# A mixture-of-experts block: where the bias is added, how the dispatch table travels, how the projections are grouped, and how the tail is put together

**Trace summary.** How to read it: one execution, slowest core, us unless ns; L and a number is a source line. 1 busy time by engine, 2 the same in 40 slices (tenths; PEclk the granted TensorE clock), 3 DMA queues, 4 the chain that set the end, 5 groups by cost and what they waited for, 6 DMA issues and landing times.

```text
span 84.1 us, 1330 instructions; the slowest of 8 cores (81.5 to 84.1 us)
## 1 busy us (share of the span) xinstructions
PE 71.8 (85%) x400; PEld 36.2 (43%) x400; DVE 44.9 (53%) x175; ACT 31.9 (38%) x80; POOL 32.9 (39%) x58
## 2 busy tenths in 40 slices
PE   0039999976679999999697899999999999999980
PEld 0015766965448333363251334435244243452770
DVE  5598635426882978359516332735708438458010
ACT  6005523432120335653637024706636255055210
POOL 6156000220600260023635999999659930000000
PEclk9999999999999999999999999999999999999997
DMA  0312994810000000295997049699800000010002
GB/s 9 124 23 67 205 195 85 191 33 8 0 0 0 0 0 16 56 179 118 254 228 173 16 131 151 100 246 211 166 0 0 8 0 0 0 62 0 0 0 62
DMA packets 8295, 6.56 MB, mean 78 GB/s; under 512 B 3424, under 2 KB 6240, under 8 KB 8288
## 3 DMA queue, kind: packets, MB, share of 16 engines
q1 hardware_dynamic: 8288, 6.47, 36.5%
HBM read 6.14 MB, written 0.33 MB: 77 GB/s over the span
## 4 chain that ended last, share of the span: by engine, by line
PE 63%; DMA 15%; DVE 9%; SPq 3%; POOL 3%; issue 2%; ACT 1%; DVEq 0%; POOLq 0%
PE bank L818 14%; PE bank L853 13%; PE bank L826 12%; DMA disp<-dispatch 11%; PE bank L690 7%; SPq L277 3%; DMA xs<-in_x 3%; PE bank L823 2%; DMA dispatch<-dT 2%; PE bank L872 2%; PE bank L717 2%; PE bank L705 2%; POOL xd L345 2%; DVE stats L492 1%; DVE tn L519 1%
## 5 line engine op out<-in xcount | busy, mean ns | idle before, releaser
L651 DVE TENSOR_TENSOR g_buf<-s_buf,bank 128x512 f32<-128x512 f32 x32 | 22.0, 688 | 20.9 <-ACT s_buf L447 19.5
L818 PE MATMUL bank<-xst,w_in 64*128 64x512 f32 x64 | 32.6, 643 | 0.0
L447 ACT ACTIVATE s_buf<-bank 128x512 f32<-128x512 f32 x32 | 19.1, 597 | 22.9 <-PE bank L818 22.7
L826 PE MATMUL bank<-xd,w_in 64*128 64x512 f32 x52 | 23.5, 605 | 0.8 <-POOL xd L345 0.8
L345 POOL TENSOR_TENSOR xd<-xst,disp 128x512 f32<-128x512 f32 x13 | 16.3, 1271 | 10.7 <-DMA disp<-dispatch 9.1
L818 PEld LDWEIGHTS bank<-xst,w_in 64*128 64x128 f32 x64 | 11.9, 199 | 11.4 <-issue 11.1
L853 PE MATMUL bank<-g_buf,w 128*64 128x512 f32 x48 | 11.6, 605 | 0.0
L826 PEld LDWEIGHTS bank<-xd,w_in 64*128 64x128 f32 x52 | 8.7, 186 | 5.1 <-issue 2.8
L823 PE MATMUL bank<-xst,w_in 64*128 64x512 f32 x12 | 8.2, 816 | 0.0
L705 PE MATMUL bank<-ident,xn 128*128 128x128 f32 x4 | 1.8, 461 | 5.6 <-DVE xn L552 5.6
L853 PEld LDWEIGHTS bank<-g_buf,w 128*64 128x64 f32 x48 | 2.9, 136 | 8.0 <-DVE g_buf L651 4.5
(11 more groups left out here) (122 smaller groups left out, 87.7 us busy)
## 6 DMA issues: line engine op xcount, KB each, us to landing
disp<-dispatch SPq DMA_DIRECT2D x4, 384.0 KB, 9.4
w_in<-in_L_ffn_w SPq DMA_DIRECT2D x4, 256.0 KB, 6.8
disp<-dispatch SPq DMA_DIRECT2D x8, 128.0 KB, 3.3
disp<-dispatch SPq DMA_DIRECT2D x2, 512.0 KB, 8.9
w<-in_L_ffn_w SPq DMA_DIRECT2D x1, 512.0 KB, 6.8
disp<-dispatch SPq DMA_DIRECT2D x2, 256.0 KB, 6.3
xs<-in_x SPq DMA_DIRECT2D x2, 128.0 KB, 2.1
out<-o_buf SPq DMA_DIRECT2D x1, 128.0 KB, 1.7
```

Of the source, the lines that this page charges most:

```text
L447: nc.scalar.activation(s_buf[:, done % S_BUFS, :], ps_h1[done % TRIPLE][:, :], ACT.Silu).then_inc(silu_done, 1)
L651: nc.vector.tensor_tensor(g_buf[:, n % G_BUFS, e, :], s_buf[:, done % S_BUFS, :], ps_h2[done % TRIPLE][:, :], ALU.mult).then_inc(hidden_ma ...
L818: nc.tensor.matmul(ps_h1[done % TRIPLE][:, :], w_in[halves[1 - e], k, e, :], xst[halves[1 - e], q, :], start=True, stop=True).then_inc(h1_ ...
L826: nc.tensor.matmul(ps_h2[done % TRIPLE][:, :], w_in[own, k, e, :], xd[own, (scaled(n) - 1) % XD_BUFS, :], start=True, stop=True).then_inc( ...
```

**Starting point.**

| what | value |
|---|---|
| time, median of 3 runs | 84.78 us (84.64 to 85.4) |
| the profiled execution's own time | 85.95 us |
| its span on the slowest core, core 1 | 84.1 us |
| spans of the 8 cores | 81.5 to 84.1 us |
| PE busy | 71.8 us, 85% of the span |
| DVE, ACT, POOL busy | 44.9, 31.9, 32.9 us |
| PE share of the chain that ended last | 63% |
| DMA share of that chain | 15%, of it `disp<-dispatch` 11% |
| one pass of an expand matmul in the steady part (chain, 56.50 us) | 0.42 us |
| ACT copy out of PSUM, 128x512 / 128x128 (timeline, 78.52 / 81.33 us) | 0.60 / 0.28 us |
| one POOL multiply of 128x512 (`xd`) | 1271 ns |
| PE busy from 50 to 78 us | 28.00 of 28.00 us |

**Reference program.**

```python
x = x + y * x                      # y: a gate per channel from a matrix square root of the covariance
t = _to_tokens(x)                  # 256 tokens an image, 64 channels
n = _ln_t(t)
logits = n @ gate_w + gate_b       # 16 experts
top_probs, top_idx = top_k(softmax(logits), 2)
top_probs = top_probs / sum(top_probs)
dispatch = sum(one_hot(top_idx, 16) * top_probs, axis=-2)
h1 = einsum('bsd,edh->bseh', n, w1)
h2 = einsum('bsd,edh->bseh', n, w2)
expert_out = einsum('bseh,eho->bseo', silu(h1) * h2, w3)
t = t + einsum('bseo,bse->bso', expert_out, dispatch)
```

**Patch.**

- The gate bias is no longer put into PSUM by a matmul of ones; VectorE adds it as it copies the logits out. The first pair's logits wait for each half of the tokens by itself.
- The table has a new layout, (pair, expert parity, step, token), is written by a DMA that ScalarE issues behind its own copy, and is read by one DMA for both halves of the partitions. Steps 3 to 7 of the first pair each have a DMA of their own; the plain steps' part is read after the second pair's first two.
- GpSimd multiplies steps 8 and 9 before it weighs the plain steps' outputs, and steps 10 to 13 stand earlier among the rest.
- `g_buf` has 8 buffers, not 6. The second pair is run as four steps of `expand`, then four of `project`.
- The last step is projected like the others. ScalarE copies the accumulator in two halves, TensorE turns each, and VectorE adds the residual as it copies the result out.

```diff
@@ -23,14 +23,14 @@
 TRIPLE = 3
-G_BUFS = 6
+G_BUFS = 8
 S_BUFS = 4
...
 TOKEN_PARTS = ((slice(0, 3), slice(3, 4)), (slice(0, J),))
-DISPATCH_PARTS = ((slice(3, 4), slice(4, 5), slice(5, EP), slice(0, PLAIN)), (slice(0, 1), slice(1, 2), slice(2, 4), slice(4, EP)))
+DISPATCH_PARTS = (tuple(slice(k, k + 1) for k in range(PLAIN, EP)) + (slice(0, PLAIN),), (slice(0, 1), slice(1, 2), slice(2, 4), slice(4, EP)))
@@ -64,8 +64,8 @@
-    dispatch = nc.dram_tensor("dispatch", (PAIRS, E, J, P), F32, kind="Internal").ap()
-    dispatch_v = dispatch.rearrange("n (k two) j p -> two n k (j p)", two=2)
+    dispatch = nc.dram_tensor("dispatch", (PAIRS, 2, EP, J, P), F32, kind="Internal").ap()
+    dispatch_v = dispatch.rearrange("n two k j p -> n two (k j p)")
@@ -143,7 +143,8 @@
         first = sb("first", [P, PAIRS, 2, J, E])
-        dtok = sb("dtok", [P, PAIRS, E, J])
+        dtok = sb("dtok", [P, PAIRS, 2, EP, J])
         dT = sb("dT", [E * J, PAIRS, P])
@@ -188,10 +189,10 @@
         dispatch_out = sems("dispatch_out", PAIRS)
-        disp_in = [[sems(f"disp_in{q}_{i}_", 2) for i in range(len(DISPATCH_PARTS[q]))] for q in range(PAIRS)]
+        disp_in = [sems(f"disp_in{q}_", len(DISPATCH_PARTS[q])) for q in range(PAIRS)]
         h1_made, h2_made, silu_done, hidden_made, xd_made = sem("h1_made"), sem("h2_made"), sem("silu_done"), sem("hidden_made"), sem("xd_made")
         y_made, y_kept, weighed, summed = sem("y_made"), sem("y_kept"), sem("weighed"), sem("summed")
-        projected, acc_kept, acc_T, last_left, last_right = sem("projected"), sem("acc_kept"), sem("acc_T"), sem("last_left"), sem("last_right")
+        projected, acc_kept, acc_left, acc_right, acc_T, last_left, last_right = sem("projected"), sem("acc_kept"), sem("acc_left"), sem("acc_right"), sem("acc_T"), sem("last_left"), sem("last_right")
         o_half, o_made, o_left, o_right = sem("o_half"), sem("o_made"), sem("o_left"), sem("o_right")
@@ -264,22 +265,18 @@
-            def write_table(q):
-                sp.wait_ge(dT_kept, q + 1)
-                sp.dma_start(dispatch[q].rearrange("e j p -> (e j) p"), dT[:, q, :]).then_inc(dispatch_out[q], 16)
             def read_table(q, parts):
...
                     own = DISPATCH_PARTS[q][i]
-                    for two in range(2):
-                        sp.dma_start(disp[halves[two], q, own, :], dispatch_v[two, q, own, :].partition_broadcast(HALF)).then_inc(disp_in[q][i][two], 16)
-            write_table(0)
-            read_table(0, (0, 1, 2, 3))
-            write_table(1)
-            read_table(1, (0, 1, 2, 3))
+                    k = own.stop - own.start
+                    sp.dma_start(disp[:, q, own, :].rearrange("p k t -> p (k t)"), dispatch_v[q, :, own.start * TOK:own.stop * TOK].unsqueeze(1).broadcast_to([2, HALF, k * TOK])).then_inc(disp_in[q][i], 16)
+            read_table(0, range(EP - PLAIN))
+            read_table(1, (0, 1))
+            read_table(0, (EP - PLAIN,))
+            read_table(1, (2, 3))
             sp.wait_ge(o_made, 1)
@@ -325,13 +322,13 @@
                 pool.wait_ge(first_weighed, 2 * (c + 1))
-                nc.gpsimd.tensor_tensor(dtok[:, c].rearrange("p e j -> p j e"), first[:, c, 0], first[:, c, 1], ALU.add).then_inc(dispatch_made, 1)
+                nc.gpsimd.tensor_tensor(dtok[:, c].rearrange("p two k j -> p j k two"), first[:, c, 0].rearrange("p j (k two) -> p j k two", two=2),
+                                        first[:, c, 1].rearrange("p j (k two) -> p j k two", two=2), ALU.add).then_inc(dispatch_made, 1)
...
                     if k == own.start:
-                        for two in range(2):
-                            pool.wait_ge(arrived[two], 16)
+                        pool.wait_ge(arrived, 16)
@@ -363,21 +360,22 @@
                 scale(n)
+            scale(8)
+            scale(9)
             weigh(0)
             weigh(1)
+            scale(10)
             add(1)
-            scale(8)
-            scale(9)
             weigh(2)
+            scale(11)
             add(2)
-            scale(10)
-            scale(11)
             scale(12)
+            scale(13)
...
             nc.gpsimd.tensor_tensor(acc[:, 0, :], acc[:, 0, :], y_buf[:, 0, :], ALU.add).then_inc(summed, 1)
-            for n in range(13, STEPS):
+            for n in range(14, STEPS):
                 scale(n)
@@ -433,6 +431,8 @@
                 nc.scalar.activation(dT[:, q, :], dispatch_psum, ACT.Copy).then_inc(dT_kept, 1)
+                act.wait_ge(dT_kept, q + 1)
+                act.dma_start(dispatch[q].rearrange("two k j p -> (two k j) p"), dT[:, q, :]).then_inc(dispatch_out[q], 16)
@@ -466,13 +466,12 @@
                 silu(n)
-                if n == 9:
+                if n == 11:
                     act.wait_ge(projected, scaled(EP - 1))
                     nc.scalar.activation(acc[:, 0, :], acc_psum[0][:, :], ACT.Copy).then_inc(acc_kept, 1)
-            act.wait_ge(projected, scaled(STEPS - 2))
-            nc.scalar.activation(acc[:, 1, :], acc_psum[1][:, :], ACT.Copy).then_inc(acc_kept, 1)
-            act.wait_ge(last_left, 1)
-            nc.scalar.activation(o_buf[:, 1, 0:J * C // 2], ps_last[0][:, 0:J * C // 2], ACT.Copy).then_inc(o_left, 1)
+            act.wait_ge(projected, scaled(STEPS - 1))
+            for own, kept in zip(columns, (acc_left, acc_right)):
+                nc.scalar.activation(acc[:, 1, own], acc_psum[1][:, own], ACT.Copy).then_inc(kept, 1)
@@ -612,11 +611,15 @@
                 dve.wait_ge(logits_made, c + 1)
+                dve.wait_ge(gb_in, 16)
                 if c == 0:
                     for i in range(2):
-                        last = nc.vector.tensor_copy(lg[:, c, i::2, :], bank[6 + i][:, 0:J // 2 * E].rearrange("p (j e) -> p j e", e=E))
+                        last = nc.vector.tensor_tensor(lg[:, c, i::2, :], bank[6 + i][:, 0:J // 2 * E].rearrange("p (j e) -> p j e", e=E),
+                                                       gb[:].unsqueeze(1).broadcast_to([P, J // 2, E]), ALU.add)
                 else:
-                    last = nc.vector.tensor_copy(lg[:, c], bank[7][:, 0:J * E].rearrange("p (j e) -> p j e", e=E))
+                    last = nc.vector.tensor_tensor(lg[:, c], bank[7][:, 0:J * E].rearrange("p (j e) -> p j e", e=E),
+                                                   gb[:].unsqueeze(1).broadcast_to([P, J, E]), ALU.add)
                 last.then_inc(logits_kept, 1)
@@ -677,11 +680,13 @@
                     hidden(n, e)
-                if n == 13:
+                if n == 14:
                     finish_first(0)
                     finish_first(1)
-            dve.wait_ge(last_right, 1)
-            nc.vector.tensor_copy(o_buf[:, 1, J * C // 2:], ps_last[1][:, 0:J * C // 2]).then_inc(o_right, 1)
+            for i, (turned, done) in enumerate(((last_left, o_left), (last_right, o_right))):
+                own = slice(i * J // 2 * C, (i + 1) * J // 2 * C)
+                dve.wait_ge(turned, 1)
+                nc.vector.tensor_tensor(o_buf[:, 1, own], ps_last[i][:, 0:J // 2 * C], xs[:, 1, own], ALU.add).then_inc(done, 1)
@@ -780,34 +785,24 @@
                     pe.wait_ge(gw_in[h], 16)
-                pe.wait_ge(gb_in, 16)
                 if c == 0:
...
                     pe.wait_ge(pooled_kept, PAIRS)
-                    pe.wait_ge(xst_left, 1)
-                    pe.wait_ge(xst_right, 1)
                 else:
...
                     pe.wait_ge(xst_kept, 1)
-                if c == 0:
-                    for h, part in enumerate(halves):
-                        first_row = slice(part.start, part.start + 1)
-                        nc.tensor.matmul(bank[6 + h][:, 0:J // 2 * E], ones[first_row, :], gb[first_row, :].unsqueeze(1).broadcast_to([1, J // 2, E]),
-                                         start=True, stop=False)
-                    for j in range(J):
-                        part = halves[j % 2]
-                        last = nc.tensor.matmul(logits_psum(c, j), xst[part, c, j * P:(j + 1) * P], gw[part, :], start=False, stop=(j >= J // 2))
-                else:
-                    nc.tensor.matmul(bank[7][:, 0:J * E], ones[0:1, :], gb[0:1, :].unsqueeze(1).broadcast_to([1, J, E]), start=True, stop=False)
-                    for j in range(J):
-                        last = nc.tensor.matmul(logits_psum(c, j), xst[0:HALF, c, j * P:(j + 1) * P], gw[0:HALF, :], start=False, stop=(j == J - 1))
+                for j in range(J):
+                    if c == 0 and j % 2 == 0:
+                        pe.wait_ge((xst_left, xst_right)[j // 2], 1)
+                    part = halves[j % 2] if c == 0 else halves[0]
+                    last = nc.tensor.matmul(logits_psum(c, j), xst[part, c, j * P:(j + 1) * P], gw[part, :], start=True, stop=True)
                 last.then_inc(logits_made, 1)
...
                 pe.wait_ge(logits_kept, q + 1)
-                nc.tensor.transpose(dispatch_psum, dtok[:, q, :, :].rearrange("p e j -> p (e j)"), ident[:]).then_inc(dispatch_T, 1)
```

(46 more changed lines are left out.)

**Forecast.** The prediction took TensorE to bound the kernel from the first logits to the tail, with one visible break at the table's return from DRAM. Terms of 0.9, 0.8, 0.7 and 0.8 us summed to 3.2, less a little: 81.8 us, range 80.8 to 83.2.

**Effect.** The edit cost 66.4% of the run time.

| | before | after |
|---|---|---|
| time, median (runs of one comparison) | 85.09 us (84.64 to 85.5, 4 runs) | 141.47 us (141.0 to 142.36, 4 runs) |
| ratio, 95% interval | 1 | 1.664 (1.651 to 1.677) |
| spans of the 8 cores | 81.5 to 84.1 us | 136.4 to 140.6 us |
| PE busy on the profiled core | 71.8 us, 85% | 86.9 us, 62% |
| mean granted clock of TensorE, 8 cores | 0.990 to 1.000 | 0.801 to 0.837 |

The account below looks back on a forecast made before the run.

Parts of the forecast that it names:

- TensorE's gap of 0.83 us before step 5: TensorE's wait before step 5: a DMA per step and half as many issues remove it, saving 0.8 us.
- Half as many issues: Table reads: with this and a DMA per step, step 5's row no longer waits for 768 KB; 0.8 us saved.
- The starvation that was warned of: Second pair's four expand steps: late plain steps' part makes GpSimd starve TensorE, 86 us; slower by over 1%: 0.04.
- The bias: Both pairs' logits: bias matmuls leave TensorE's queue, 0.64 us and about 0.3 us, giving 0.9 us.
- The tail: End of the kernel, from 78.47 to 82.07 us: 3.60 us becomes 2.8 us, 0.8 us less.
- The round trips between expand and project: TensorE's turns from expand to project and back: two fewer round trips save about 0.7 us.
- The predicted savings: Whole kernel: bias, step 5 gap, round trips and tail sum to 3.2 us, a little of it given back.

**Why the prediction was wrong.**

The prediction was 81.8 us with a range of 80.8 to 83.2; the kernel took 141.5 us.

**The main cause: each joined read of the table kept only about 2 of the 16 DMA engines busy.** The change reads a row of the table for both halves of the partitions with one DMA, whose source has the shape [2, 64, n]. In the changed kernel the engines were busy 0.13 of the time, 2.1 of 16, and moved 52 GB/s, where before they moved 175. At that rate the 4.2 MB of the table take 81 us. In the trace the first read is issued at 32.5 us, and the last part is first used at 119.1 us. With nothing but this read put back into two DMAs of 64 partitions, the changed kernel took 90.9 us, so the join is worth some 51 of the 56 us. Put alone into the kernel before, with as many issues and bytes, it took the time from 84.8 to 146.8 us. And a single DMA whose outermost dimension was raised from 2 to 4 and to 16 moved 51, 102 and 226 GB/s. The share of the 16 engines was 0.13, 0.26 and 0.95 in these three, close to one engine for each row, and 0.9 to 1.0 with two DMAs of 64 partitions; other numbers of rows were not run.

**The step that failed** is the one on the table's reads: that with a DMA for each step and half as many issues, step 5's row comes sooner and TensorE's gap of 0.83 us before step 5 goes. I priced a DMA by its bytes at the rate of the kernel before and by its issues, and never asked whether the new access pattern gets that rate. It got 52 GB/s in place of 175, and TensorE waited 41.6 us for `xd` in place of 0.83. The diff showed it: the `broadcast_to([2, HALF, ...])`. "Half as many issues" was off too: the reads went from 16 DMAs to 10. Once the read is in two halves, the gap before step 5 is gone, but on the slowest core TensorE then waits for `xd` at steps 3, 10 and 11, 3.0 us in all. And only that one core of the kernel before, its slowest, had the gap; the other seven had no wait for `xd`, so on them this term had nothing to save.

**A slow clock on top.** TensorE's granted clock averaged 0.80 to 0.84 in the changed kernel, against 0.99 to 1.00. It was at 0.50 after TensorE had stood for 22.8 us, and four expand passes then took 2.17 us, not 1.22. Part of the 56 us is this, but it came with the waits: with the reads in two halves seven of the eight cores averaged 0.980 to 1.000.

**The starvation that was warned of is there, but it is second, and its cause is another.** The prediction named as the strongest way to end slower that the plain steps' part of the table arrives so late that GpSimd, weighing these steps around steps 10 and 11, starves TensorE in the middle of four expand steps, and priced it at 86 us. With the reads in two halves the kernel took 90.9 us, and TensorE on the slowest core waited 1.73 us at step 10 and 0.86 us at step 11. It is not the late arrival: with the plain steps' part read first as well, the kernel took 90.65 us. The traces put it down to the four in a row and to GpSimd's new order. Before the change GpSimd started the `xd` of steps 10 and 11 back to back at 57.67 us and no core waited. With the reads in two halves it started step 10's at 57.06 us and TensorE stood waiting for it; step 11's came at 60.73 us, behind two operations on the plain steps. With two steps in a row put back as well the kernel took 87.0 us (1.028 of before, against 1.070), and 1.60 us of wait at step 11 were left. So the four in a row are worth about 4 us. The traces show two parts of that: the waits themselves, and on some cores a clock that falls after them. With the reads in two halves the clock of the slowest core was 0.50 from 60 to 70 us, and 16 project passes took 5.60 us there. Another core of that execution, which waited 3.4 us at the same three steps with a clock of 1.00, took 3.58 us for them. The first ended at 88.4 us and the other at 84.8, so most of what the slowest core lost is the clock behind the waits.

**The other terms.** As sums they agree with the rows, but not in all their parts.
- The bias: the first logits take 1.05 us of TensorE, not 0.64 + 0.97. That is 0.56 us less, for 0.64 predicted. The second pair's took 0.9 us, not 1.35, some 0.46 us less for 0.3 predicted, so the two together come to 1.0 for 0.9.
- The tail: 0.89 us for one step of project (5.33 us for 24 passes), then 1.89 us to the end, 2.78 us together, for 2.8 predicted and 3.60 before. The total is right by luck, as two errors cancel: two half copies of 0.4 us each were counted and only one, 0.39 us, stands in the chain, and TensorE's turning of the accumulator was counted at 0.45 us and takes 1.12.
- The round trips between expand and project: 24 project passes in a row take 5.33 us, where three groups of eight took 5.61, 0.28 us more, and each turn left out saves 0.20 us; two of them and the 0.28 us make the 0.7 us predicted. But these savings need TensorE to be the bound there, and four steps in a row took that away.

**What stays open.** The last 2 us over before, with the reads in two halves and two steps in a row, are only argued: the slowest core of the trace has 1.60 us of wait at step 11 behind two operations of GpSimd on the plain steps, and 0.79 us at step 3. The old order of GpSimd was not tried by itself. The predicted savings were never seen in a kernel's time. The spans give a hint of them: in that same execution the three cores that waited for `xd` 0.3 us or not at all ended at 80.0 to 81.1 us, where the seven cores without such a wait in the kernel before ended at 81.5 to 83.1. Reading the plain steps' part first was tried, and made no difference clear of the spread (88.64 to 91.5 us, against 90.23 to 94.55).

**What to carry to other kernels.**

Before joining DMAs to save issues, look at the outermost dimension of the source's access pattern: here 2 meant 51 GB/s, 4 meant 102 and 16 meant 226, and joining 20 reads into 10, to save issues of 0.6 us each, cost some 51 us. In a profile the sign is a DMA that everyone waits for beside a low, flat DMA share; multiply the share by 16 to see how many engines' worth of work is done, here 2.1. And when compute steps are put in a row to save turns, ask what the steps in between were hiding: here two project steps gave step 10's row and GpSimd's queue most of the time they needed.

**What the runs showed of the hardware that was not expected.**

- The rate was 51 GB/s with 2 rows outermost and 102 with 4, 25.5 GB/s for each row. With 16 rows it was 226 to 231 GB/s, 14 GB/s for each, at a share of 0.95 to 0.97. So with all 8 cores reading, an engine moved more when 2 or 4 engines' worth of a core's 16 were busy (25.5 GB/s) than when nearly all were (14).
- An issue on SyncE's queue is not always 0.6 us. Behind the slow reads single issues took up to 14.75 us, so the issuing queue itself was held. This is the timeline of the changed kernel:

```profile
71.33 14.75 SPq L274 DMA_DIRECT2D disp<-dispatch  x1
```

- A write of 32 KB took 1.79 us with no table read queued (the first pair's, with the reads in two halves) and 6.68 us with the plain steps' 768 KB read ahead of the second pair's, where it took 2.06 us without them, though ScalarE issued it and SyncE the reads. So another queue did not keep the write clear of the reads here.
- With the reads in two halves, two cores of one execution had waits for rows at the same three steps, 3.0 and 3.4 us in all. The granted clock fell to 0.50 on the first and stayed at 1.00 on the second, and their spans were 88.4 and 84.8 us.
